# Two-layer graph attention: three engines' bodies reordered, and a wait of GpSimd taken out

### What is the reference?

```python
def _gat_layer(h_in, W, a_s, a_d, b, src, dst, n):
    Hh, Cc = a_s.shape
    h = (h_in @ W).reshape(n, Hh, Cc)
    alpha_s = jnp.sum(h * a_s, axis=-1)
    alpha_d = jnp.sum(h * a_d, axis=-1)
    e = jax.nn.leaky_relu(alpha_s[src] + alpha_d[dst], 0.2)
    m = jax.lax.stop_gradient(jax.ops.segment_max(e, dst, num_segments=n))
    ex = jnp.exp(e - m[dst])
    alpha = ex / jax.ops.segment_sum(ex, dst, num_segments=n)[dst]
    out = jax.ops.segment_sum(h[src] * alpha[:, :, None], dst, num_segments=n)
    return out.reshape(n, Hh * Cc) + b
...
h = jax.nn.gelu(_gat_layer(x, W0, a_src0, a_dst0, b0, src, dst, n), approximate=False)
h = jax.nn.gelu(_gat_layer(h, W1, a_src1, a_dst1, b1, src, dst, n), approximate=False)
```

### What was edited?

GpSimd no longer waits, ahead of the eighth gather of a step, for the first seven to land. On VectorE the shares of the finished step, which read TensorE's sums, move from the head of the body behind the weighing and the scan of partitions, and the logits of the landed step and the one-hots of its edges come after them. On TensorE old sums are handed over for the finished step in place of the weighed one, so that they read the heir matrix of the body before; the parts of the sum stand otherwise around the next rows and the carries. On ScalarE the shares move behind the weighing.

```diff
--- before.py
+++ after.py
@@ -487,10 +487,6 @@
                         nc.gpsimd.sem_inc(gathers_begun, 1)
                         index = edge[u][:, E_SRC, :].bitcast(I32)
                         for j in range(SLOTS):
-                            if j == SLOTS // 2:
-
-                                pool.wait_ge(s["landed"][u], t.i * (16 * SLOTS) + 16 * (SLOTS // 2))
-                                nc.gpsimd.sem_inc(gathers_begun, 1)
                             nc.gpsimd.indirect_dma_start(
                                 out=G[u][:, j, :], out_offset=None, in_=table[L][0:N, :],
                                 in_offset=bass.IndirectOffsetOnAxis(ap=index[:, j:j + 1], axis=0)).then_inc(s["landed"][u], 16)
@@ -611,14 +607,14 @@
                     act.dma_start(out[bass.ds(base, P), :], y_out[t.half][:]).then_inc(stored, 16)
 
             def act_body(stored_, finished, weighed, landed, known_):
-                if finished:
-                    shares(finished)
                 if weighed:
                     exponentials(weighed)
                 if stored_:
                     move_actT(stored_)
                 if weighed:
                     weigh_last(weighed)
+                if finished:
+                    shares(finished)
                 if stored_:
                     store(stored_)
                 if finished:
@@ -975,29 +971,29 @@
                     nc.vector.tensor_tensor(y_out[t.half][:], act_o[t.half][:], x_row[t.u][:], ALU.add).then_inc(s["y_ready"], 1)
 
             def dve_body(stored_, finished, weighed, landed, known_):
-                if finished:
-                    node_shares(finished)
+
                 if weighed:
                     falls(weighed)
                 if landed:
                     take_values(landed)
                     scan_runs(landed)
                     run_maxima(landed)
-                    logits_of_edges(landed)
-                if finished:
-                    node_totals(finished)
                 if weighed:
                     for nth in range(DVE_PARTS):
                         weigh(weighed, nth)
                 if landed:
                     scan_partitions(landed)
                 if finished:
+                    node_shares(finished)
+                if landed:
+                    one_hots_of_edges(landed)
+                    logits_of_edges(landed)
+                if finished:
+                    node_totals(finished)
                     node_means(finished)
                 if known_:
                     one_hots_of_nodes(known_)
                     logit_parts(known_)
-                if landed:
-                    one_hots_of_edges(landed)
                 if finished:
                     residual(finished)
 
@@ -1118,17 +1114,18 @@
                     transpose_act(stored_)
                 if landed:
                     ends_to_rows(landed)
+                if finished:
+                    hand_over(finished)
                 if weighed:
-                    hand_over(weighed)
                     sum_up(weighed, 0)
-                    sum_up(weighed, 1)
                 if stored_:
                     next_rows(stored_)
                 if weighed:
-                    sum_up(weighed, 2)
+                    sum_up(weighed, 1)
                 if landed:
                     carries_back(landed)
                 if weighed:
+                    sum_up(weighed, 2)
                     sum_up(weighed, 3)
                 if known_:
                     logits_to_edges(known_)
```

### What does the profiler show before the change?

One profiled execution on the slowest core, in us unless ns is written; L12 is line 12 of the kernel. 1 busy time (PEld: TensorE's weight loads), 2 busy tenths in 40 slices (PEclk: granted clock), 3 DMA queues, 4 the chain that ended last, 5 costly groups with the idle time before them and its releaser, 6 DMA issues.

```text
span 4754.2 us, 55671 instructions
## 1 busy us (share of the span) xinstructions
PE 2770.3 (58%) x9786; PEld 1906.6 (40%) x9786; DVE 3548.9 (75%) x12391; ACT 2243.6 (47%) x7167; POOL 3046.1 (64%) x3188
## 2 busy tenths in 40 slices
PE   6556666666666666666644555555555555555555
PEld 5344444444444444444433333333333333333333
DVE  5577777777777777777756777777777777777777
ACT  4344444444444444444433444444444444444444
POOL 3366666666666666666646666666666666666664
PEclk9777777777777777777767777777777777777777
DMA  6444444444444444444434445545545545544543
GB/s 212 139 130 134 133 134 135 134 134 134 133 134 134 133 134 133 134 133 134 133 85 134 137 137 140 139 138 140 139 139 141 140 140 139 140 139 137 138 138 96
DMA packets 325448, 645.46 MB, mean 136 GB/s; under 512 B 97250, under 2 KB 194954, under 8 KB 325306
## 3 DMA queue, kind: packets, MB, share of 16 engines
q0 software_dynamic: 151008, 429.04, 33.5%
q1 hardware_dynamic: 128520, 171.76, 12.2%
q10 hardware_dynamic: 45890, 44.36, 2.7%
HBM read 597.18 MB, written 47.71 MB: 136 GB/s over the span
## 4 chain that ended last, share of the span: by engine, by line
POOL 53%; issue 24%; DMA 14%; PE 5%; DVE 2%; POOLq 0%; ACT 0%; SPq 0%; DVEq 0%; ACTq 0%
POOL rows_all L494 53%; DMA rows_all<-table,edge 13%; PE bank L1090 3%; PE bank L1040 1%; DMA table<-row 1%; DVE stats L742 0%; PE bank L1098 0%; DMA xg<-in_x_dram 0%; DVE hnT L764 0%; DVE of_node L927 0%; PE bank L1028 0%; DVE node_logit L925 0%; PE bank L1112 0%; POOLq L487 0%; DVE mv L747 0%
## 5 line engine op out<-in xcount | busy, mean ns | idle before, releaser
L494 POOL DMA_INDIRECT rows_all<-table,edge x3136 | 3006.2, 959 | 1657.5 <-issue 1056.6
L1090 PE MATMUL bank<-rows_all,onehot 128*128 128x264 f32 x6272 | 1926.5, 467 | 6.0 <-DVE rows_all L851 5.0
L1090 PEld LDWEIGHTS bank<-rows_all,onehot 128*128 128x128 f32 x6272 | 1429.5, 235 | 467.6 <-DVE rows_all L851 169.9
L1077 PE MATMUL bank<-ident,ahead 128*4 128x128 f32 x224 | 83.2, 371 | 1470.5 <-DVE behind L864 1470.5
L565 ACT ACTIVATE rows_all<-rows_all 128x64 f32<-128x64 f32 x3584 | 877.9, 337 | 3.7
L851 DVE TENSOR_TENSOR rows_all<-rows_all,bank 128x768 f32<-128x768 f32 (+1 forms) x672 | 659.1, 1038 | 0.0
L1077 PEld LDWEIGHTS bank<-ident,ahead 128*4 128x4 f32 x224 | 18.4, 82 | 1548.3 <-DVE behind L864 1548.3
L856 DVE COPY value<-rows_all 128x56 f32<-128x56 f32 x224 | 55.7, 249 | 770.4 <-DMA rows_all<-table,edge 770.4
L1098 PE MATMUL bank<-total,heir 128*128 128x264 f32 x448 | 278.4, 725 | 419.4 <-DVE heir L954 419.4
L603 ACT ACTIVATE row<-bank 128x264 f32<-128x264 f32 x112 | 43.7, 390 | 921.9 <-PE bank L1112 921.9
L871 DVE TENSOR_TENSOR onehot<-bank,dloc 128x1792 f32<-128x1792 f32 x224 | 453.5, 2025 | 7.7
(11 more groups left out here) (170 smaller groups left out, 3654.8 us busy)
## 6 DMA issues: line engine op xcount, KB each, us to landing
dst_b<-dst_row SPq DMA_DIRECT2D x224, 448.0 KB, 4.0
rows_all<-table,edge POOLq DMA_INDIRECT x3136
self_row<-table SPq DMA_DIRECT2D x224, 132.0 KB, 2.5
table<-row ACTq DMA_DIRECT2D x113, 132.0 KB
x_row<-in_x_dram SPq DMA_DIRECT2D x112, 128.0 KB, 2.1
out_dram<-y_out ACTq DMA_DIRECT2D x112, 128.0 KB
table<-row ACTq DMA_DIRECT2D x24, 528.0 KB, 3.7
xg<-in_x_dram SPq DMA_DIRECT2D x24, 512.0 KB, 3.6
```

Of the source, the lines that this page charges most:

```text
L494: nc.gpsimd.indirect_dma_start(out=G[u][:, j, :], out_offset=None, in_=table[L][0:N, :], in_offset=bass.IndirectOffsetOnAxis(ap=index[:, j ...
L1090: last = nc.tensor.matmul(bank[3 + t.half][:, 0:ROW], onehot[t.half][:, j, :], G[t.u][:, j, :], start=(j == 0), stop=(j == SLOTS - 1))
```

### How long did it take before?

| What | Value |
|---|---|
| time, median of 3 (lowest, highest) | 4757.32 us (4755.33, 4759.39) |
| the profiled execution's own time | 4756.02 us |
| its span | 4754.2 us |
| VectorE (DVE) busy | 3548.9 us, 75% |
| GpSimd (POOL) busy | 3046.1 us, 64% |
| TensorE (PE) busy | 2770.3 us, 58% |
| ScalarE (ACT) busy | 2243.6 us, 47% |
| chain that ended last | POOL 53%, issue 24%, DMA 14%, PE 5%, DVE 2% |

### Did it help?

The kernel now needs 10.9% less time.

The kernel after takes 4237.03 us (median of 8 runs, 4234.03 to 4244.74) against 4757.29 us of the kernel before: ratio 0.8907, 95% interval 0.8897 to 0.8917, 10.9% faster.

The account below looks back on a forecast made before the run. The prediction took GpSimd's stream of gathers, with its stop in each step, to bound the kernel: 4757 - 530 = 4227 us, plus about 13 us for collisions, gives 4240 us, range 4200 to 4360.

Parts of the forecast that it names:

- The price of one stop: GpSimd's mid-step wait for seven gathers: 2.67 us less the ordinary 0.30 us gap, about 2.37 us, 530 us over 224 steps.
- GpSimd would then set the pace at 17.6 us a step: GpSimd's gather stream: without the stop a step takes 17.6 us in place of 20.0, if other engines can follow.
- The rival that VectorE would need 18.2 us a step: VectorE's body: the milder rival, 18.2 us a step, giving about 4360 us; no separate chance given.
- VectorE's new order would matter because it keeps VectorE's body below that pace: VectorE's body: moving its request removes the 207.6 us wait for TensorE's sums, 0.9 us a step, staying below 17.6 us.
- 13 us added for gathers that collide with other loads: GpSimd's gathers: more frequent collisions with the other loads add about 13 us, from 4227 to 4240 us.
- The rival that each issue grows by 0.17 us or more when gathers pile up in their queue: GpSimd's 3136 issues: 0.17 us each eats the whole gain, 0.20 us gives about 4855 us; no separate chance given.

### Why was the prediction right, and where it was not?

The main cause is the stop, GpSimd's wait for the first seven gathers of each step to land. With this wait taken out alone, the order of the bodies as it was, the kernel took 4289.6 us in place of 4753.5 us (ratio 0.903), and GpSimd's idle time ahead of its gathers fell from 1657.5 to 1129.3 us, by 528.2 us. With the whole change it fell by 533.7 us, and the kernel took 4237.0 us.

- **The price of one stop, 2.37 us net of the ordinary gap, 530 us over 224 steps:** right; 528.2 us of idle time went with the stop alone out. Taking the gap of 0.30 us off each wait is what made it so: the 597.6 us of the waits as listed would have been 70 us too many.
- **GpSimd would then set the pace at 17.6 us a step and nothing else would hold it up:** right. Its gathers follow each other with gaps of 0.30 us, 14 of them at 0.964 us on average make 17.7 us a step, and VectorE still waits 437.1 us in all for landings. The rival that VectorE would need 18.2 us a step did not come.
- **VectorE's new order would matter because it keeps VectorE's body below that pace:** this step failed. With the stop out and the old order kept, with VectorE's wait for TensorE's sums (206.8 us) and TensorE's wait for the heir matrix (440.2 us) all still there, GpSimd waited for no other engine, and VectorE still waited 304.9 us for landings. Taking those waits away bought at most the 5.5 us by which GpSimd's idle time differs (1129.3 against 1123.8 us). The new order is worth some 50 us all the same (4289.6 us without it, 4237.0 us with it), by a way that the prediction did not have: the mean gather takes 964 ns in place of 978 ns, 45.8 us over 3136 gathers, since VectorE's operations meet GpSimd's gathers at other moments. With the new order and the stop kept this went the other way: gathers 32.2 us longer in all, kernel 0.6% slower than before.
- **13 us added for gathers that collide with other loads:** the size was about right (gathers 15.9 us longer in all), the cause was not, and no row gave the 13 us. Of the 282 gathers that take over 1.0 us in the kernel after, all but one end 0.77 to 0.87 us behind an operation of VectorE, and with the old order kept the same term was 61.7 us (3067.9 against 3006.2 us). So that the forecast of 4240 us came within 3 us of the measured time is in part luck.
- **The rival that each issue grows by 0.17 us or more when gathers pile up in their queue:** it did not come. A gather took 5 ns more on average, and the gap stayed at 0.30 us.

That VectorE's operations stretch gathers is shown by three edits that leave the order alone. With one operand of one VectorE addition moved from SBUF to PSUM, in the old order with the stop out, the gather beside this addition went back to 0.95 us and the time from 4289.6 to 4270.5 us; of the 71 us that its stretch had cost, some 44 us came back mostly at the next gather, which then met other operations. With 0.27 us of useless work put ahead of that addition, a copy or another addition, the same gather grew and the kernel took 4334.2 and 4341.9 us; the gathers grew by 45.8 and 50.2 us in all, and the spans by 45.2 and 53.4 us. In the kernels before and after and in six variants of them the span is the gathers' busy time, plus the idle time ahead of them, plus 90.5 to 92.9 us.

Not shown: which property of an operation keeps the gather out, and which of the moves in the new order makes its meetings cheaper. An addition with an operand in PSUM let the gather pass at one place, and at another a gather stood still through one like it. With the same operand in PSUM the new order was no faster: 4248.5 us against 4237.0 us.

### What carries over to other kernels?

Where one engine issues a stream and stands still inside it, price the stop by its wait less the gap that would be there anyway, and check the next engine's own body against the new pace, landing to landing. Once the issuing engine is the only limit, as here, waits of the others cost next to nothing, but whatever lengthens its single instructions costs in full: compare their mean duration between kernels, not only the waits. Where a loop locks the engines to each other, the same operations meet in every step, so 0.36 us on one gather was paid in 200 of 224 of them here; an order that is slower beside a wait can be faster without it.

### What did the runs show of the hardware that was not expected?

- A gather of 128 rows that takes 0.95 us by itself took 1.32 to 1.44 us in three steps read from the timelines when it began under a run of short VectorE operations, and it ended 0.82 to 0.83 us after the last of them; the longest, with one more operation in the run, took 1.74 us. The large one-hot comparison, 2.02 us with one operand in PSUM, stretched none of the 326 gathers that began under it in the kernel after: the longest of them took 0.96 us.
- Extra work on VectorE that lies wholly within its slack (0.27 us a step, with 1.4 us to spare) cost the kernel 45 to 52 us, none of it as a wait.
- The reordered bodies alone made the kernel 0.6% slower with the stop in place, and some 50 us faster without it.
